# Two-layer graph network on one core: the last layernorm's scale and shift moved to ScalarE, and the order of the steady steps rewritten on four engines

## The chip, the cores and the metric

One core of a Trainium2 chip (trn2) runs the whole kernel in one launch. The metric is the device time of that launch in microseconds. Before the change it is 2925.93 us, the median of three runs (2925.61 to 2926.91).

## The reference

The input is `x`, 64 graphs of 256 nodes with 512 features, and one adjacency matrix of 256 by 256 for all of them. Each graph goes through two layers:

```python
# layer 0: graph convolution, residual, layernorm
mi, mj = x @ Wi.T, x @ Wj.T                       # Wi, Wj: halves of W
h = layernorm(x + deg * (mi + b) + adj @ mj)
# layer 1: masked attention with 8 heads of 64, residual, layernorm
q, k, v = h @ Wq.T + bq, h @ Wk.T + bk, h @ Wv.T + bv
p = softmax(where(adj == 0, -inf, q @ k.T / 8))
out = layernorm(h + (p @ v) @ Wo.T + bo)          # (z - mean) / sqrt(var + eps)
```

## The kernel before

Every matrix product is made in split precision: an operand is kept as a rounded high part and a low part (`..._hi`, `..._lo`), and a product is three passes, high by high, low by high, high by low. ScalarE (ACT) makes most high parts as copies; VectorE (DVE) and GpSimd (POOL) make the low parts by a subtraction.

The graphs are software-pipelined. One step `b` (63 of them, then `last_step`) runs the attention of graph `b`, the first layer and the q, k, v products of graph `n = b + 1`, the output projection `y` and last layernorm of graph `b - 1`, and the preparation of `x` of graph `b + 2`. The order within a step is written out by hand, once for each engine, in five functions called `step`; semaphores tie the engines together. Each engine works strictly in its own order, so an instruction whose wait is not fulfilled holds all that stand behind it.

TensorE (PE) goes through a step in this order (L698 to 726): `scores(b, 0)`; seven `first_layer` products U1, Z1, U2, M2, U3, Z2, U4 (L535); the transposes of the probabilities of the first pair of heads; scores of pair 2; `aggregate`; `y(b-1, 0)`, `y(b-1, 1)`; `attend(b, 0)`; `transpose_h(n, 0)`; scores of pair 3; `transpose_h(n, 1)`; `q(n, 0)`, `q(n, 1)`; `attend(b, 1)`; `k(n, 0)`, `k(n, 1)`; `v(n, 0)`; `attend(b, 2)`; `v(n, 1)`; `attend(b, 3)`. Matmuls written by the common helper all carry line L498 and are told apart by their tiles: `av<-pT` is attend, `proj<-mj,wk` is k, `proj<-wo` is y (hT lies in the storage of mj, so h's parts read as `mj_hi`, `mj_lo`).

The probabilities of a pair of heads `g` go this way: `maxima_of_head` on VectorE (L1043), `exponentials` on ScalarE (L825), `inverse_sums` on VectorE (L1054), then the first head is scaled by `normalise_even` on ScalarE (L834) and the second by `normalise_odd` on GpSimd (L391). Pair 0 is transposed by TensorE. Pairs 1 to 3 are transposed in 32 by 32 blocks by `flip` on VectorE (L1074) and then sent by `move` on the SyncE queue to DRAM (`bounce`, L280) and back in four transfers (`pT_raw`, L285); `p_high` on ScalarE (L856) and `p_low` (two of them, L400 on GpSimd, the second one of pair 3 L1078 on VectorE) split them for `attend(b, g)`. `pT_hi` is one buffer for all pairs, so `p_high(b, g)` waits for `attend(b, g - 1)`; `flip(b, g)` also waits for it.

The layernorms run as `norm_stats` (L1134), `norm_mean` (L1140) on VectorE, `root` on GpSimd (L415, L418: variance plus epsilon, to the power of -1/2), and `norm_apply` on VectorE (L1145, two instructions, one for each half of the rows, which count up `normed`). The one of `h` is waited for by `transpose_h` and by `sum_x`, the four additions of GpSimd on the next `x` (L349 to L354); the one of the output is waited for by the store on the SyncE queue. Other names below: `o_low_part` (L862), the copy of attend's lower half out of PSUM on ScalarE; `o_sum` (L1088) on VectorE, `o_high` (L869) on ScalarE and `split_o` (L423) on GpSimd, which prepare attend's result for `y`; `add_bias` (L395), `x_low` (L368) and `residual` (L409) on GpSimd.

Of the kernel before, what the change touches and what calls it, by code (L numbers as in the profile page):

```python
# [32 lines left out]
P = 128  # L33
# [8 lines left out]
def build(nc, x, xT, adj, adjT, w0T, b0, wqT, wkT, wvT, woT, bq, bk, bv, bo, out):  # L42
# [33 lines left out]
    with ExitStack() as ctx:  # L76
# [92 lines left out]


# [52 lines left out]
        normed = {k: sem(f"normed_{k}") for k in ("h", "out")}  # L223

# [118 lines left out]
        def _(pool):  # L343
# [110 lines left out]
            def step(b, parity, y_=True, ahead=True):  # L454
                n = b + 1
                if y_: split_o(b - 1, 3)
# [3 lines left out]
                mj_low(n, 1)  # L460
                normalise_odd(b, 2)
                root("h", n)
# [3 lines left out]
                if ahead: sum_x(b + 2)  # L466
                p_low(b, 2, 0)
                p_low(b, 2, 1)
                if ahead: add_bias(b + 2, parity)
                if y_: root("out", b - 1)  # L470
# [3 lines left out]
                split_o(b, 0)  # L474
                split_o(b, 1)
                split_o(b, 2)
                residual(n, 1 - parity, stored=y_)
# [18 lines left out]
        def _(pe):  # L496
# [201 lines left out]
            def step(b, parity, y_=True, ahead=True):  # L698
# [16 lines left out]
                transpose_h(n, 0, 1 - parity)  # L715
                scores(b, 1, only=3)
                transpose_h(n, 1, 1 - parity)
                q(n, 0)
                q(n, 1)
                attend(b, 1)  # L720
# [44 lines left out]
        def _(act):  # L765
# [91 lines left out]

            def o_low_part(b, g, first=False):
# [12 lines left out]
            def step(b, parity, y_=True, ahead=True):  # L871
                n = b + 1
                if y_: v_high(b, 0)
                if y_: o_low_part(b - 1, 3)
# [5 lines left out]
                if y_: o_high(b - 1, 3)  # L880
                exponentials(b, 0)
                normalise_even(b, 1)
                mj_high(n, 0)
                normalise_even(b, 0)
                mj_high(n, 1)
                mj_high(n, 2)
                pt_high(b, 0, 0, not y_)
                exponentials(b, 2)
                pt_high(b, 0, 1, not y_)
                normalise_even(b, 2)  # L890
                o_low_part(b, 0, not y_)
                hT_high(n, 0)
                hT_high(n, 1)
                p_high(b, 1)
                exponentials(b, 3)
                normalise_even(b, 3)
                o_high(b, 0, not y_)
                q_high(n, 0)
                o_low_part(b, 1)
                p_high(b, 2)  # L900
                q_high(n, 1)
                k_high(n, 0)
                if ahead: x_high(b + 2, 0)
                if ahead: x_high(b + 2, 1)
                o_high(b, 1)
                k_high(n, 1)
                o_low_part(b, 2)
                p_high(b, 3)
                o_high(b, 2)
# [47 lines left out]
            def last_step(b):  # L957
# [24 lines left out]
                o_high(b, 1)  # L982
                o_high(b, 2)
                o_low_part(b, 3)
                o_high(b, 3)

            steps(act, step, last_step)


# [392 lines left out]
```

## Time and profile before

| | |
|---|---|
| median of the runs | 2925.93 us |
| profiled execution | 2926.99 us |
| its span in the profile | 2925.2 us |
| granted clock of TensorE, mean | 0.996 |
| busy: TensorE, VectorE, ScalarE, GpSimd | 97%, 77%, 64%, 64% |
| DMA, mean rate | 105 GB/s |

The span is the time from the first to the last instruction of the profiled execution. Busy time of TensorE is modelled from the starts of its matmuls. In a timeline, each row is an instruction or a run of like ones (`x2`): start, duration, engine, line, operation, tiles; in brackets stands how long the engine was idle before it and what released it.

### The profile page before, as it was taken

How to read it: one execution, taken by the hardware profiler on the slowest of the kernel's cores; microseconds unless marked ns; L12 is line 12 of the kernel's file. 1: busy time of each engine (PE TensorE's matmuls, PEld its weight loads, DVE VectorE, ACT ScalarE, POOL GpSimd, SP SyncE). 2: the span in 40 equal slices, each digit the busy share in tenths (PEclk: the TensorE clock that was granted, in tenths of full speed). 3: DMA queues.
4: the chain of work that ended last, by engine and by line, in shares of the span. 5: the costliest groups of instructions: out<-in, count | busy, mean ns of one | idle time of the engine just before them, and what ended most of it. 6: DMA issues, size and time to landing. Idle time of an engine off the chain costs nothing.

```text
span 2925.2 us, 59805 instructions
## 1 busy us (share of the span) xinstructions
PE 2845.6 (97%) x18584; PEld 2457.2 (84%) x18584; DVE 2258.0 (77%) x5774; ACT 1871.2 (64%) x4874; POOL 1883.9 (64%) x1794
## 2 busy tenths in 40 slices
PE   6999999999999999999999999999999999999997
PEld 5888888888888888888888888888888888888886
DVE  7687777777877877778778777777787787777776
ACT  4666666666666666666666666666666666666665
POOL 5667666576676675665766766657667667666573
PEclk9999999999999999999999999999999999999999
DMA  4333333333333333333233333333333332333321
GB/s 137 109 102 102 115 100 108 108 98 111 107 100 112 103 100 110 105 108 105 96 115 102 104 110 103 105 108 103 112 101 100 115 100 100 115 100 108 107 92 60
DMA packets 282405, 306.72 MB, mean 105 GB/s; under 512 B 18817, under 2 KB 214913, under 8 KB 282369
## 3 DMA queue, kind: packets, MB, share of 16 engines
q1 hardware_dynamic: 282368, 306.26, 32.1%
q8 instruction: 19, 0.31, 0.0%
q14 instruction: 18, 0.14, 0.0%
HBM read 173.55 MB, written 132.64 MB: 105 GB/s over the span
## 4 chain that ended last, share of the span: by engine, by line
POOL 36%; issue 31%; PE 23%; DVE 7%; POOLq 1%; ACT 0%; DMA 0%; DVEq 0%; SPq 0%
PE proj L535 12%; POOL pT_lo L400 10%; POOL xb L395 5%; PE proj L498 4%; POOL probs L391 4%; POOL xs_lo L368 3%; PE attn L660 3%; POOL oT_lo L423 3%; DVE hb L1145 3%; POOL hb L409 3%; POOL mj_lo L379 2%; PE av L498 2%; POOL xs_raw L352 2%; POOL xs_raw L349 1%; DVE pT_lo L1078 1%
## 5 line engine op out<-in xcount | busy, mean ns | idle before, releaser
L400 POOL TENSOR_TENSOR pT_lo<-pT_raw,pT_hi 128x512 fp32r<-128x512 f32 x315 | 403.3, 1297 | 402.7 <-ACT pT_hi L856 402.7
L825 ACT ACTIVATE probs<-probs,row_min 128x256 f32<-128x256 f32 x1024 | 509.0, 499 | 225.5 <-DVE row_min L1043 222.9
L391 POOL TENSOR_TENSOR probs<-probs,row_inv 128x512 f32<-128x512 f32 x256 | 266.9, 1043 | 434.1 <-DVE row_inv L1054 434.1
L1043 DVE CUSTOM_DVE_ANT_0 probs<-attn,mask_add 128x256 f32<-128x256 f32 x1024 | 375.9, 418 | 41.8 <-PE attn L660 39.8
L862 ACT COPY o_part<-av 64x512 f32<-64x512 f32 x256 | 149.6, 584 | 395.1 <-PE av L498 389.1
L535 PE MATMUL proj<-wji_hi,xs_hi 128*128 128x512 f32 x896 | 363.4, 406 | 14.7 <-DVE wji_lo L1222 10.8
L535 PE MATMUL proj<-wji_hi,xs_lo 128*128 128x512 f32 x896 | 355.6, 397 | 0.0
L535 PE MATMUL proj<-wji_lo,xs_hi 128*128 128x512 f32 x896 | 355.6, 397 | 0.0
L1074 DVE STREAM_TRANSPOSE probs<-probs 128x1024 f32<-128x1024 f32 x189 | 234.7, 1242 | 114.5 <-PE av L498 114.5
L616 PE MATMUL proj<-mj_hi,wq_hi 128*128 128x256 f32 x1024 | 293.4, 286 | 11.3 <-DVE mj_lo L997 11.3
L1145 DVE TENSOR_SCALAR hb<-hb,mean_var_out,rstd_out 128x512 f32<-128x512 f32 x128 | 156.4, 1261 | 188.1 <-POOL rstd_out L418 188.0
L368 POOL TENSOR_TENSOR xs_lo<-xs_raw,xs_hi 128x768 fp32r<-128x768 f32 x126 | 295.9, 2349 | 0.2
L616 PE MATMUL proj<-mj_hi,wq_lo 128*128 128x256 f32 x1024 | 288.6, 282 | 0.0
L616 PE MATMUL proj<-mj_lo,wq_hi 128*128 128x256 f32 x1024 | 288.2, 281 | 0.0
L498 PE MATMUL av<-pT_hi,v_both 128*128 128x256 f32 x1016 | 258.7, 287 | 30.0 <-DVE pT_lo L1078 25.9
L498 PE MATMUL proj<-mj_hi,wk_lo 128*128 128x256 f32 x1024 | 287.7, 281 | 0.0
L498 PE MATMUL proj<-mj_hi,wk_hi 128*128 128x256 f32 x1024 | 287.6, 281 | 0.0
L498 PE MATMUL proj<-mj_lo,wk_hi 128*128 128x256 f32 x1024 | 287.3, 281 | 0.0
L1088 DVE SCALAR_TENSOR_TENSOR oT<-av,bv_cols,o_part 64x256 f32<-64x256 f32 x512 | 242.9, 474 | 17.0 <-ACT o_part L862 13.4
L834 ACT ACTIVATE probs<-probs,row_inv 128x256 f32<-128x256 f32 x512 | 232.1, 501 | 36.0 <-DVE row_inv L1054 36.0
L498 PE MATMUL av<-pT_lo,v_both 128*128 128x256 f32 x1016 | 252.3, 282 | 0.0
L498 PEld LDWEIGHTS av<-pT_hi,v_both 128*128 128x128 f32 x1016 | 191.2, 188 | 62.8 <-issue 53.0
(126 smaller groups left out, 8611.2 us busy)
## 6 DMA issues: line engine op xcount, KB each, us to landing
bounce<-probs SPq DMA_DIRECT2D x189, 512.0 KB, 2.6
pT_raw<-bounce SPq DMA_DIRECT2D x756, 128.0 KB, 3.0
xs_raw<-in_xT SPq DMA_DIRECT2D x64, 512.0 KB, 4.1
xb<-in_x SPq DMA_DIRECT2D x64, 512.0 KB, 3.4
out<-hb SPq DMA_DIRECT2D x64, 512.0 KB, 2.8
w_raw<-in_w0T SPq DMA_DIRECT2D x8, 256.0 KB, 5.6
stage<-in_wqT SPq DMA_DIRECT2D x1, 1024.0 KB, 10.6
stage<-in_wkT SPq DMA_DIRECT2D x1, 1024.0 KB, 12.5
```

Source lines behind the costliest of these rows:

```text
L368: pool.tensor_tensor(xs_lo[:, blocks, :, :], xs_raw[:, blocks, :, :], xs_hi[:, blocks.start - 1:blocks.stop - 1, :, :].bitcast(F32), ALU.s ...
L391: pool.tensor_tensor(e, e, inv, ALU.mult).then_inc(norm_odd_done, 1)
L400: pool.tensor_tensor(pT_lo[:, g % 2, :, :, i, :, :], pT_raw[:, g % 2, :, :, i, :, :], pT_hi[:, :, :, i, :, :].bitcast(F32), ALU.subtract). ...
L498: return pe.matmul(dst, lhsT, rhs, start=start, stop=stop)
L535: last = pe.matmul(proj[bank_][:, :], a[:, c, :], w[:, c, :, :].rearrange("p k o -> p (k o)"), start=(start and j == 0), stop=(j == len(te ...
L616: last = pe.matmul(dst[:, c, :], w[:, kk, cols], h[:, kk, :], start=(part == 0 and c == 0 and kk == 0 and j == 0), stop=(part == 1 and kk ...
L825: last = nc.scalar.activation(e, e, ACT.Exp, bias=row_min[:, g % 2, s:s + 1], scale=-1.0, accum_out=row_sum[:, g % 2, s:s + 1])
L834: last = nc.scalar.activation(e, e, ACT.Copy, scale=row_inv[:, g % 2, r:r + 1])
L1043: last = V.tensor_tensor_reduce(out=out_, in0=in_, in1=mask_, scale=1.0, scalar=MIN_CEILING, op0=ALU.add, op1=ALU.min, accum_out=row_min[: ...
L1074: V.transpose(both, both).then_inc(flip_done, 1)
L1088: last = V.scalar_tensor_tensor(out=oT[i * HALF:(i + 1) * HALF, g, :], in0=av[0:HALF, i * N:(i + 1) * N], scalar=bv_cols[:, 2 * g + i:2 * ...
L1145: V.tensor_scalar(row(r), row(r), mean_var[which][:, r, 0:1], rstd[which][:, r:r + 1], ALU.subtract, ALU.mult).then_inc(normed[which], 1)
```

## The change

The scale and shift of the last layernorm leave VectorE in all steps: VectorE's `norm_shift` computes `shift = -mean * rstd` for both row halves in one small instruction, and ScalarE's new `norm_out` computes `rstd * z + shift` in two instructions of 128 by 512. Only the last graph keeps `norm_apply`. `norm_mean` of the output waits for the earlier `norm_out`, which reads `rstd` and `shift`. Besides, the orders of `step` on GpSimd, TensorE, ScalarE and VectorE are rewritten. SyncE's is as before.

```diff
 # GpSimd, step
-                if y_: split_o(b - 1, 3)
                 normalise_odd(b, 1)
                 normalise_odd(b, 0)
                 mj_low(n, 0)
                 mj_low(n, 1)
+                if y_: split_o(b - 1, 3)
+                root("h", n)
                 normalise_odd(b, 2)
-                root("h", n)
+                if ahead: sum_x(b + 2)
                 p_low(b, 1, 0)
                 p_low(b, 1, 1)
                 normalise_odd(b, 3)
-                if ahead: sum_x(b + 2)
                 p_low(b, 2, 0)
+                if y_: root("out", b - 1)
+                if ahead: add_bias(b + 2, parity)
                 p_low(b, 2, 1)
-                if ahead: add_bias(b + 2, parity)
-                if y_: root("out", b - 1)
+                split_o(b, 0)
                 if ahead: x_low(b + 2, 0)
                 p_low(b, 3, 0)
                 if ahead: x_low(b + 2, 1)
-                split_o(b, 0)
                 split_o(b, 1)
+                residual(n, 1 - parity, stored=y_)
                 split_o(b, 2)
-                residual(n, 1 - parity, stored=y_)
 # TensorE, step
                 transpose_h(n, 0, 1 - parity)
+                transpose_h(n, 1, 1 - parity)
                 scores(b, 1, only=3)
-                transpose_h(n, 1, 1 - parity)
                 q(n, 0)
+                attend(b, 1)
                 q(n, 1)
-                attend(b, 1)
 # ScalarE
+            def norm_out(n, parity):
+                act.wait_ge(shift_done, n + 1)
+                for r in range(R):
+                    nc.scalar.activation(hb[:, parity, r, :], hb[:, parity, r, :], ACT.Identity, bias=shift[:, r:r + 1],
+                                         scale=rstd["out"][:, r:r + 1]).then_inc(normed["out"], 1)
...
                 mj_copy(n, U2)
-                if y_: o_high(b - 1, 3)
                 exponentials(b, 0)
                 normalise_even(b, 1)
+                if y_: o_high(b - 1, 3)
+                normalise_even(b, 0)
                 mj_high(n, 0)
-                normalise_even(b, 0)
                 mj_high(n, 1)
                 mj_high(n, 2)
                 pt_high(b, 0, 0, not y_)
+                pt_high(b, 0, 1, not y_)
                 exponentials(b, 2)
-                pt_high(b, 0, 1, not y_)
                 normalise_even(b, 2)
                 o_low_part(b, 0, not y_)
                 hT_high(n, 0)
+                p_high(b, 1)
                 hT_high(n, 1)
-                p_high(b, 1)
                 exponentials(b, 3)
+                o_low_part(b, 1)
+                if ahead: x_high(b + 2, 0)
+                o_high(b, 0, not y_)
                 normalise_even(b, 3)
-                o_high(b, 0, not y_)
                 q_high(n, 0)
-                o_low_part(b, 1)
+                q_high(n, 1)
                 p_high(b, 2)
-                q_high(n, 1)
                 k_high(n, 0)
-                if ahead: x_high(b + 2, 0)
-                if ahead: x_high(b + 2, 1)
                 o_high(b, 1)
+                if y_: norm_out(b - 1, 1 - parity)
                 k_high(n, 1)
                 o_low_part(b, 2)
                 p_high(b, 3)
+                if ahead: x_high(b + 2, 1)
                 o_high(b, 2)
...
                 o_high(b, 3)
+                norm_out(b - 1, 0)
 # VectorE
             def norm_mean(which, n):
+                if which == "out" and not (type(n) is int and n == 0):
+
+                    dve.wait_ge(normed["out"], R * n)
+                    dve.nop(nofuse=True)
...
+            def norm_shift(n):
+                dve.wait_ge(rstd_done["out"], n + 1)
+                V.scalar_tensor_tensor(out=shift[:, :], in0=mean_var["out"][:, :, 0], scalar=-1.0, in1=rstd["out"][:, :],
+                                       op0=ALU.mult, op1=ALU.mult).then_inc(shift_done, 1)
...
                 inverse_sums(b, 1)
-                l0_sum(n, M2, other)
+                l0_sum(n, U3, other)
                 inverse_sums(b, 0)
-                l0_sum(n, U3, other)
                 l0_sum(n, Z2, other)
+                l0_sum(n, U4, other)
                 flip(b, 1)
-                l0_sum(n, U4, other)
                 maxima_of_head(b, 2, 0)
+                pt_low(b, 0, 0)
+                agg_sum(n, 0, other)
                 maxima_of_head(b, 2, 1)
-                agg_sum(n, 0, other)
-                pt_low(b, 0, 0)
                 agg_sum(n, 1, other)
                 norm_stats("h", n, 0, read["agg"], h_row[other])
-                inverse_sums(b, 2)
                 norm_stats("h", n, 1, read["agg"], h_row[other])
                 norm_mean("h", n)
+                if y_: y_sum(b - 1, 0, other)
+                inverse_sums(b, 2)
                 pt_low(b, 0, 1)
-                if y_: y_sum(b - 1, 0, other)
                 norm_apply("h", n, h_row[other])
                 if y_: y_sum(b - 1, 1, other)
                 flip(b, 2)
...
                 inverse_sums(b, 3)
+                flip(b, 3)
+                if y_: norm_stats("out", b - 1, 0, read["y"], hb_row[other])
+                q_low(n, 0)
                 if y_: norm_stats("out", b - 1, 1, read["y"], hb_row[other])
-                flip(b, 3)
-                q_low(n, 0)
+                if y_: norm_mean("out", b - 1)
                 o_sum(b, 1)
-                if y_: norm_mean("out", b - 1)
                 q_low(n, 1)
                 k_low_half(n, 0)
-                if y_: norm_apply("out", b - 1, hb_row[other])
+                if y_: norm_shift(b - 1)
                 o_sum(b, 2)
                 p_low(b, 3, 1)
                 k_low_half(n, 1)
```

At the head of a step, ScalarE now copies `o_low_part(b-1, 3)` before `v_high(b, 0)`, and VectorE does `o_sum(b-1, 3)` before `v_low(b, 0)` and `v_low(b, 1)` one head's maxima later.

## Rows read from the trace of the kernel before

**Rows 1.** The page: the span, and busy time of each engine

```profile
span 2925.2 us, 59805 instructions
PE 2845.6 (97%) x18584; PEld 2457.2 (84%) x18584; DVE 2258.0 (77%) x5774; ACT 1871.2 (64%) x4874; POOL 1883.9 (64%) x1794
```

**Rows 2.** Waits of TensorE over the span: total us, times, longest us

```profile
PE av L498 <- DVE pT_lo L1078: 25.9, 63, 0.4
PE proj L616 <- DVE mj_lo L997: 11.3, 63, 0.6
```

**Rows 3.** Windows view, one steady step: length, busy us of PE, PEld, DVE, ACT, POOL

```profile
1406.88:1451.68 44.80, 44.21 (x293) 38.26 (x291) 34.76 (x90) 28.95 (x77) 29.39 (x30) 1.00 0.32 105
```

**Rows 4.** Timeline of TensorE in that step: start us, duration us, what

```profile
1427.15 0.60 PE L588 MATMUL proj<-ident,xb 128*128 128x128 f32 x4
...
1429.42 0.36 PE L616 MATMUL proj<-mj_hi,wq_hi 128*128 128x256 f32 x1 [0.17 <-DVE mj_lo L997]
...
1435.18 0.28 PE L498 MATMUL av<-pT_hi,v_both 128*128 128x256 f32 x1
...
1436.14 0.28 PE L498 MATMUL proj<-mj_hi,wk_hi 128*128 128x256 f32 x1
...
1448.10 0.39 PE L498 MATMUL proj<-wv_lo,mj_hi 128*128 128x512 f32 x1
1448.91 0.38 PE L498 MATMUL av<-pT_hi,v_both 128*128 128x256 f32 x1 [0.42 <-DVE pT_lo L1078]
```

**Rows 5.** Timeline of VectorE in that step

```profile
1417.79 0.47 DVE L1114 SCALAR_TENSOR_TENSOR xb<-proj,deg,xb 128x256 f32<-128x256 f32 x1
...
1420.68 0.69 DVE L1120 TENSOR_TENSOR xb<-proj,xb 128x512 f32<-128x512 f32 x1 [0.32 <-PE proj L498]
...
1423.92 0.25 DVE L1140 BATCH_NORM_AGGREGATE mean_var_h<-stats_h 128x2 f32<-128x6 f32 x2
...
1425.33 1.00 DVE L1145 TENSOR_SCALAR xb<-xb,mean_var_h,rstd_h 128x512 f32<-128x512 f32 x2
...
1427.35 1.25 DVE L1074 STREAM_TRANSPOSE probs<-probs 128x1024 f32<-128x1024 f32 x1 [0.25 <-PE av L498]
1428.58 0.69 DVE L997 TENSOR_TENSOR mj_lo<-proj,mj_hi 128x512 fp32r<-128x512 f32 x1
...
1444.09 2.05 DVE L1145 TENSOR_SCALAR hb<-hb,mean_var_out,rstd_out 128x512 f32<-128x512 f32 x1 [3.04 <-POOL rstd_out L418]
...
1447.51 1.26 DVE L1078 TENSOR_TENSOR pT_lo<-pT_raw,pT_hi 128x512 fp32r<-128x512 f32 x1
```

**Rows 6.** Timeline of GpSimd in that step

```profile
1423.32 1.04 POOL L391 TENSOR_TENSOR probs<-probs,row_inv 128x512 f32<-128x512 f32 x1 [4.91 <-DVE row_inv L1054]
...
1424.59 0.70 POOL L418 TENSOR_TENSOR rstd_h<-var_eps_h,power_cols 128x2 f32<-128x2 f32 x1
1430.47 2.55 POOL L400 TENSOR_TENSOR pT_lo<-pT_raw,pT_hi 128x512 fp32r<-128x512 f32 x2 [5.17 <-ACT pT_hi L856]
...
1435.28 0.74 POOL L349 TENSOR_TENSOR xs_raw<-xs_raw 128x256 f32<-128x256 f32 x1
...
1438.19 1.29 POOL L400 TENSOR_TENSOR pT_lo<-pT_raw,pT_hi 128x512 fp32r<-128x512 f32 x1
...
1444.02 1.84 POOL L368 TENSOR_TENSOR xs_lo<-xs_raw,xs_hi 128x768 fp32r<-128x768 f32 x1
1446.93 1.30 POOL L400 TENSOR_TENSOR pT_lo<-pT_raw,pT_hi 128x512 fp32r<-128x512 f32 x1 [1.07 <-ACT pT_hi L856]
```

**Rows 7.** Timeline of ScalarE at attend 2's end; then its scaling group's mean ns

```profile
1445.74 0.58 ACT L862 COPY o_part<-av 64x512 f32<-64x512 f32 x1 [2.83 <-PE av L498]
...
L834 ACT ACTIVATE probs<-probs,row_inv 128x256 f32<-128x256 f32 x512 | 232.1, 501 | 36.0 <-DVE row_inv L1054 36.0
```

**Rows 8.** SyncE's queue in that step, then the page's DMA issues, us to landing

```profile
1422.26 2.55 SPq L285 DMA_DIRECT2D pT_raw<-bounce  x4
...
bounce<-probs SPq DMA_DIRECT2D x189, 512.0 KB, 2.6
```

More of the change, by code:

```diff
@@ L168, in build @@
         rstd = {k: sb(f"rstd_{k}", [P, R]) for k in ("h", "out")}
+        shift = sb("shift", [P, R])
         adj_i = xb[:, 1, 0, :].bitcast(I32)
@@ L223, in build @@
         normed = {k: sem(f"normed_{k}") for k in ("h", "out")}
+        shift_done = sem("shift_done")
         def probs_row(g, i, r, tail):
@@ L872, in step @@
                 n = b + 1
+                if y_: o_low_part(b - 1, 3)
                 if y_: v_high(b, 0)
-                if y_: o_low_part(b - 1, 3)
                 if y_: v_high(b, 1)
@@ L1149, in step @@
                 n, other = b + 1, 1 - parity
+                if y_: o_sum(b - 1, 3)
                 if y_: v_low(b, 0)
-                if y_: o_sum(b - 1, 3)
                 maxima_of_head(b, 1, 0, not y_)
@@ L1154, in step @@
                 l0_sum(n, U1, other)
+                maxima_of_head(b, 0, 0, not y_)
                 if y_: v_low(b, 1)
-                maxima_of_head(b, 0, 0, not y_)
                 maxima_of_head(b, 0, 1, not y_)
@@ L1159, in step @@
                 l0_sum(n, U2, other)
+                l0_sum(n, M2, other)
                 inverse_sums(b, 1)
-                l0_sum(n, M2, other)
+                l0_sum(n, U3, other)
                 inverse_sums(b, 0)
-                l0_sum(n, U3, other)
                 l0_sum(n, Z2, other)
+                l0_sum(n, U4, other)
                 flip(b, 1)
-                l0_sum(n, U4, other)
                 maxima_of_head(b, 2, 0)
+                pt_low(b, 0, 0)
+                agg_sum(n, 0, other)
                 maxima_of_head(b, 2, 1)
-                agg_sum(n, 0, other)
-                pt_low(b, 0, 0)
                 agg_sum(n, 1, other)
                 norm_stats("h", n, 0, read["agg"], h_row[other])
-                inverse_sums(b, 2)
                 norm_stats("h", n, 1, read["agg"], h_row[other])
                 norm_mean("h", n)
+                if y_: y_sum(b - 1, 0, other)
+                inverse_sums(b, 2)
                 pt_low(b, 0, 1)
-                if y_: y_sum(b - 1, 0, other)
                 norm_apply("h", n, h_row[other])
@@ L1183, in step @@
                 hT_low(n, 1)
-                if y_: norm_stats("out", b - 1, 0, read["y"], hb_row[other])
                 maxima_of_head(b, 3, 1)
@@ L1334, in last_step @@
                 o_sum(b, 3)
-                norm_apply("out", b - 1, hb_row[0])
+                norm_shift(b - 1)
             steps(dve, step, last_step)
```

## The prediction

> **What bounds the kernel now.** I read the page first: TensorE is busy for 97% of the span, every other engine for at most 77% [rows 1]. So a change on the other engines can only give back, or add to, TensorE's gaps. The view of waits names them: of the waits that come back in every step, one is at `attend(b, 3)` for `p_low(b, 3, 1)` and one is at `q(n, 0)` for `hT_low` [rows 2]. The windows view gives one steady step, 1406.88 to 1451.68: 44.80 us, of which TensorE is busy for 44.21 [rows 3]. All times below belong to this step. The busy time hides a little: at `attend(b, 3)` the last v matmul starts at 1448.10 and the next one at 1448.91, where the v matmuls follow each other after 0.23 (the last twelve take 2.79), and the first matmul after the gap lasts 0.38 in place of 0.28 [rows 4]. So this gap costs 0.58, and 0.10 for starting anew, about 0.7 a step; the one at q costs about 0.3. With some 62 steps the first is worth 42 us, and both are the most that can be won.
>
> **What holds attend 3.** The chain starts where attend 2 ends: ScalarE copies `o_low_part` at 1445.74, having been idle for 2.83 [rows 7]; `p_high(b, 3)` follows; GpSimd's `p_low(b, 3, 0)` runs 1446.93 to 1448.23 and VectorE's `p_low(b, 3, 1)` from 1447.51 to 1448.77 [rows 5, 6]; TensorE starts 0.14 later, 1448.91. VectorE's part ends 0.54 behind GpSimd's. That is no chance: the output's apply shows the same. Its first instruction started at 1444.09, 0.07 after GpSimd's `x_low` (1444.02 to 1445.86), and took 2.05, so it ended at 1446.14, 0.28 after GpSimd; the two instructions for `h`, with GpSimd idle, took 1.00 together [rows 5, 6]. An instruction of VectorE of this kind that starts while GpSimd is at work waits for GpSimd's to end.
>
> The Trainium skill, page "SBUF — State Buffer", section "Who interferes with whom", says this as a rule: VectorE in a two-port mode, or with two SBUF inputs, and GpSimd exclude each other, and whichever starts first holds the port for its whole instruction. By that rule, the trace agrees with 2.05 against about 0.5. With the lock the walk below gives +0.42 a step, without it 0.
>
> **The normalisation.** Removed from VectorE: two instructions of the output's apply. Where it stood, it ended before `o_sum(b, 2)`, and the `p_low(b, 3, 1)` behind that started 0.58 after GpSimd's had started and ended with it anyway [rows 5, 6]. VectorE was not what ended last: to start earlier would not let it end earlier, as the port is GpSimd's from 1446.93. Gain 0. Added to VectorE: `norm_shift`, one instruction on 2 elements a row (bound 0 to 0.25, the aggregation of two such columns [rows 5]; I take 0.1), in VectorE's idle time. Added to ScalarE: two instructions of 512 elements a row. No row shows this form; the 256-element scaling takes 0.50 [rows 7], so each lies between 0.50 and 1.00, and I take 0.7, 1.4 in all. It stands ahead of `k_high(n, 1)`, `o_low_part(b, 2)` and `p_high(b, 3)`, so a late shift would hold attend 3. The cover is the idle 2.83 [rows 7]; the shift is moved forward with `root` and `norm_mean`. Carried on as below, it is there about 1.3 before it would decide. Cost 0. The new wait of `norm_mean` is on the `norm_out` of the step before, long over; what is queued behind it is `o_sum(b, 1)`. Cost 0. The store on SyncE gets its data earlier and nobody waits for it; at the very end `norm_apply` of the last graph stays. Cost 0.
>
> **The order, walked along the step.** Up to 1417.79 both orders meet the same TensorE rows: `v_low`, the sums and the halves of mj keep 0.2 or more before TensorE needs them (for instance `v_low(b, 1)` ends 0.2 before M2). `flip(b, 1)` moves behind the U4 sum: 1417.79 + 0.39 + 1.24 = 1419.42 in place of 1417.55. On VectorE this is absorbed by its idle time: flip, `maxima(2, 0)` 0.70 and `pt_low` 0.60 end at about 1420.65, and `agg_sum` is released by TensorE at 1420.68 as before [rows 5]. Of its transfers: the first was sent at 1417.57 beside the load of the next x and took until 1422.26, when the four loads back are issued; alone one takes 2.6 [rows 8]. Sent at 1419.45 it lands at 1422.1 to 1423, and `p_high(b, 1)` starts over 1 us after its data. Cost 0, and 0.1 at worst.
>
> From 1420.68 to the apply at 1425.33 VectorE's new sequence differs by `maxima(2, 1)`, 0.70, in place of `pt_low(b, 0, 0)`, 0.60. It was ready at 1425.26, so now at 1425.36. GpSimd's order turns: `root("h")` first. The mean ends at 1424.17 [rows 5], now 0.02 later; the two instructions of root start 0.08 and 0.35 behind, so rstd ends at 1425.24 (it was 1425.29 [rows 6]) and `normalise_odd(b, 2)`, ready since 1424.9, starts at 1425.21. It takes 1.04 [rows 6]: until 1426.25. So it starts 0.15 ahead of the apply and has the port. The apply then ends as the output's did: first part 0.28 behind GpSimd, second 0.46 later, 1426.99 in place of 1426.33. `transpose_h` needs it 0.14 before 1427.15 [rows 4]: just met, 0 to 0.1. `y_sum` and `flip(b, 2)` follow, the flip from 1427.51 in place of 1427.35, `hT_low` ends at 1429.37 and q starts at 1429.51 in place of 1429.42 [rows 4, 5]. The turned transpose and scores 3 don't help here: q waits for `hT_low(n, 0)` either way.
>
> **Where the new gap is.** `attend(b, 1)` now stands between q's halves. From q to attend 1 it was 5.76 for two halves [rows 4], so one takes 2.91 with its start, and attend 1 is due at 1429.51 + 2.91 = 1432.42. It needs both `p_low(b, 1)`, and `sum_x` has been put ahead of them. `sum_x` needs the apply: start 1426.99 + 0.08 = 1427.07. It occupies 1438.19 - 1435.28 = 2.91 [rows 6]. The two `p_low` take 2.55 [rows 6]: 1429.98 to 1432.53. TensorE starts 0.14 later, if GpSimd signals as VectorE does: 1432.67. That is a wait of 0.25, and 0.10 for starting anew.
>
> **The sum.** Attend 1 and q's second half end at 1432.67 + 0.10 + 0.96 (attend, 1435.18 to 1436.14 [rows 4]) + 2.83 = 1436.56, in place of 1436.14: +0.42. From there on k, v, attend 2 are as before if their inputs come in time. Walked with the durations of GpSimd's seven rows from 1438.19 to 1446.93 [rows 6] and VectorE's rows beside them, `q_low`, `p_low(b, 2, 1)` and GpSimd's readiness for `p_low(b, 3, 0)` are each about 0.25 ahead. Attend 3's chain hangs on attend 2's end and keeps its gap of 0.58. A steady step takes 45.22 in place of 44.80, and 62 of them 26 us. Against the profiled execution's 2926.99 (span 2925.2 and 1.8 around it, 0.04% above the median) that is 2953.0; from the median, 2952.0. I predict 2952.
>
> Bounds: the wait at attend 1 is a difference of two sums of some ten terms, each good to 0.02 to 0.05, so 0.1 to 0.5 with the start anew, and the q start adds 0 to 0.1: +0.25 to +0.65 a step, 2941 to 2966. If one of the covers of 0.25 is gone too, another 0.3 at the most comes on top.
>
> **The rivals.**
> 1. No change: VectorE's apply gets the port first, or `normalise_odd` doesn't hold it. Then it ends at 1426.4, `sum_x` starts at 1426.5 and `p_low` ends at 1431.9 at the latest, before attend 1 is due at 1432.33. Step 44.80, 2926. Against it: GpSimd's lead of 0.15, where 0.07 was enough at 1444.02; for it: the lead is a difference of small terms. Decides at a lead of 0. Chance 0.15.
> 2. Faster: the change does what the removal suggests. VectorE, free of the apply, ends `p_low(b, 3, 1)` with `p_high`, and attend 3 starts right after v: 0.7 a step, 2884, or part of it. It decides if VectorE's `p_low` can run beside GpSimd's. Against it: `p_low(b, 3, 1)` ending 0.54 behind GpSimd's in every step, with a steady wait of 0.4 at TensorE 63 times [rows 2]. Chance 0.08.
> 3. Slower by more: a cover of 0.25 fails, at `attend(b, 2)` (GpSimd's `add_bias` now lies ahead of `p_low(b, 2, 1)`) or at attend 3 (`split_o(b, 0)` ahead of `x_low`), or `norm_out` comes late: 0.8 to 1.1 a step, 2975 to 2994. Chance 0.13.
>
> **How the numbers follow.** The forecast has 0.64. A difference under 0.2%, 6 us, is about what a measurement of this kernel can't tell from none. Faster 0.08; same 0.15 and 0.01 of the forecast's lower edge, 0.16; slower 0.76. The range must leave out no more than 0.2: from 2925, which takes in the first rival, to 2968, above the forecast's upper bound; it leaves out the second and nearly all of the third rival.
>
> **What would show it.** In the profile of the changed kernel: a new wait of TensorE at `av` for GpSimd's `pT_lo` (L400's successor), 0.1 to 0.25, some 60 times; the wait for VectorE's `pT_lo` at attend 3 unchanged at 0.4; `h`'s apply with one instruction of about 1.15 in place of 0.54, started behind `normalise_odd`; the step at 45.2; ScalarE's `norm_out` at about 0.7 each and its `o_low_part` still released by TensorE. I am wrong if the apply is still 1.00 for both, if `p_low(b, 1)` ends before q's first half, or if attend 3's wait shrinks.

## The result, and the profile after

The changed kernel takes 2956.68 us, the median of four runs (2955.58 to 2958.48), where the kernel before, run beside it, takes 2926.42 (2925.61 to 2926.98). The ratio is 1.0104, with a 95% interval of 1.0087 to 1.0122: about 1% slower. The forecast was 2952, with a range of 2925 to 2968. The profiled execution took 2958.48 us.

The page of the kernel after has the span and the engines' busy times. They answer to [rows 1]:

```profile
span 2956.7 us, 59931 instructions
PE 2857.2 (97%) x18584; PEld 2466.5 (83%) x18584; DVE 2198.7 (74%) x5711; ACT 1946.4 (66%) x5000; POOL 1876.1 (63%) x1794
```

VectorE lost 59 us of work, and ScalarE took on 75. TensorE's matmuls are the same 18584, and its span got 31.5 longer. Busy time tells nothing of the loss: TensorE has 97% in both.

The windows view places it. Its columns are the stretch, its length, the busy time of PE, PEld, DVE, ACT and POOL with the number of instructions, the granted clock (a share of full speed), the DMA share and GB/s. These rows are of the kernel before: its first four steps, the steps from the fifth on, and the last step with the tail.

```profile
9.31:197.89 188.58, 170.04 (x1048) 144.86 (x1048) 140.51 (x309) 107.81 (x255) 116.27 (x95) 0.96 0.34 111
197.89:2839.64 2641.75, 2607.14 (x17112) 2254.39 (x17110) 2052.89 (x5252) 1711.89 (x4485) 1733.32 (x1653) 1.00 0.32 105
2839.64:2925.20 85.56, 68.39 (x428) 57.92 (x426) 58.22 (x160) 47.26 (x132) 33.52 (x39) 0.93 0.16 56
```

The same three stretches of the kernel after, and the steady step that answers to [rows 3]:

```profile
10.30:199.91 189.61, 170.46 (x1048) 144.84 (x1048) 139.36 (x307) 110.00 (x259) 116.47 (x96) 0.96 0.32 108
199.91:2868.44 2668.53, 2615.71 (x17112) 2261.36 (x17110) 1996.68 (x5193) 1781.99 (x4603) 1726.10 (x1653) 1.00 0.31 104
2868.44:2956.70 88.26, 71.02 (x428) 60.29 (x426) 56.31 (x158) 50.17 (x136) 32.75 (x38) 0.89 0.16 54
1421.21:1466.44 45.23, 44.33 (x293) 38.35 (x291) 33.74 (x89) 30.16 (x79) 29.24 (x30) 1.00 0.31 104
```

The middle stretch holds 59 steps and grew by 26.8 us: 0.454 a step. What lies ahead of the first step grew by 1.0, the first four steps by 1.0, the last by 2.7. One steady step, from 1421.21, has 45.23 in place of 44.80. Its TensorE rows, at the places of [rows 4]:

```profile
1443.79 0.36 PE L619 MATMUL proj<-mj_hi,wq_hi 128*128 128x256 f32 x1 [0.38 <-DVE mj_lo L1008]
...
1446.48 0.28 PE L619 MATMUL proj<-mj_hi,wq_lo 128*128 128x256 f32 x1
1446.59 0.28 PE L619 MATMUL proj<-mj_lo,wq_hi 128*128 128x256 f32 x1
...
1446.98 0.39 PE L501 MATMUL av<-pT_hi,v_both 128*128 128x256 f32 x1
...
1463.66 0.38 PE L501 MATMUL av<-pT_hi,v_both 128*128 128x256 f32 x1 [0.41 <-DVE pT_lo L1089]
```

The new gap stands between 1446.59 and 1446.98, q's last matmul and the first of `attend(b, 1)`: 0.39 from start to start where 0.11 is the pace, and 0.39 for the first matmul in place of 0.28. No bracket names it. The profile models a matmul's end as 0.28 after its start. So of the idle 0.27 (0.39 less the pace) the last matmul's tail hides some 0.16, and neither a bracket nor the view of waits names the 0.11 that is left. The gap has to be read from the starts.

The view of waits, with its columns as in [rows 2], has only these two of every step:

```profile
PE av L501 <- DVE pT_lo L1089: 26.1, 63, 0.5
PE proj L619 <- DVE mj_lo L1008: 23.8, 63, 0.6
```

The first is as before (25.9). The second doubled, from 11.3 to 23.8, and is nearly empty of meaning: q starts 22.58 into the step, where it was 22.54. The wait looks longer because scores 3, which stood between the two transposes, now stands behind both and ends sooner; the input that q waits for comes 0.04 later.

VectorE and GpSimd around the apply of `h`, the places of [rows 5] and [rows 6]:

```profile
1439.67 1.65 DVE L1165 TENSOR_SCALAR xb<-xb,mean_var_h,rstd_h 128x512 f32<-128x512 f32 x2
...
1445.71 0.96 DVE L1099 SCALAR_TENSOR_TENSOR oT<-av,bv_cols,o_part 64x256 f32<-64x256 f32 x2
...
1456.77 1.01 DVE L1159 SCALAR_TENSOR_TENSOR shift<-mean_var_out,rstd_out 128x2 f32<-128x2 f32 x1
```

```profile
1439.54 1.04 POOL L394 TENSOR_TENSOR probs<-probs,row_inv 128x512 f32<-128x512 f32 x1
1441.48 0.73 POOL L352 TENSOR_TENSOR xs_raw<-xs_raw 128x256 f32<-128x256 f32 x1 [0.90 <-DVE xb L1165]
...
1444.38 2.54 POOL L403 TENSOR_TENSOR pT_lo<-pT_raw,pT_hi 128x512 fp32r<-128x512 f32 x2
...
1455.33 2.43 POOL L398 TENSOR_TENSOR xb<-xb,deg_b 128x1024 f32<-128x1024 f32 x1
```

`normalise_odd(b, 2)` starts at 1439.54, the apply 0.13 behind it, and the apply takes 1.65 in place of 1.00. `sum_x` waits for it until 1441.48; `p_low(b, 1)` follows, ends at 1446.92, and TensorE starts 0.06 later. That is the forecast's chain, link for link:

| into the step | forecast | after |
|---|---|---|
| `normalise_odd(b, 2)` starts | 18.33 | 18.33 |
| apply of `h` ends | 20.11 | 20.11 |
| `sum_x` starts | 20.19 | 20.27 |
| q starts | 22.63 | 22.58 |
| `p_low(b, 1, 1)` ends | 25.65 | 25.71 |
| `attend(b, 1)` starts | 25.79 | 25.77 |
| length of the step | 45.22 | 45.23 |

On ScalarE, the two halves of `norm_out` stand in one row of the timeline (they and the shift, as groups of the lines view, in the second fence):

```profile
1457.81 1.52 ACT L864 ACTIVATE hb<-hb,shift,rstd_out 128x512 f32<-128x512 f32 x2 [2.21 <-DVE shift L1159]
1460.50 0.58 ACT L871 COPY o_part<-av 64x512 f32<-64x512 f32 x1 [0.44 <-PE av L501]
```

```profile
L864 ACT ACTIVATE hb<-hb,shift,rstd_out 128x512 f32<-128x512 f32 x126 | 95.9, 809 | 135.7 <-DVE shift L1159 135.7
L1159 DVE SCALAR_TENSOR_TENSOR shift<-mean_var_out,rstd_out 128x2 f32<-128x2 f32 x63 | 61.5, 977 | 0.0
```

`norm_out` takes 0.81 each, and `o_low_part(b, 2)` behind it is still released by TensorE, so it costs nothing on ScalarE. The shift of two elements a row takes 0.98 on average: in this step GpSimd's `add_bias` ran from 1455.33 to 1457.76, and the shift, started at 1456.77, ended 0.02 after it. The last of the 63 runs while GpSimd is idle (2941.28 to 2944.63), and takes 0.16:

```profile
2944.14 0.16 DVE L1159 SCALAR_TENSOR_TENSOR shift<-mean_var_out,rstd_out 128x2 f32<-128x2 f32 x1
```

### The profile page after: what moved, and what is told of

Its sections match the earlier page's. It is cut to its first block, busy times and chain, and to the rows that moved or that the text cites. A ratio compares the mean times of both kernels' runs of the same rounds, so it can differ in the third digit from the quotient of the medians.

```text
span 2956.7 us, 59931 instructions
## 1 busy us (share of the span) xinstructions
PE 2857.2 (97%) x18584; PEld 2466.5 (83%) x18584; DVE 2198.7 (74%) x5711; ACT 1946.4 (66%) x5000; POOL 1876.1 (63%) x1794
## 4 chain that ended last, share of the span: by engine, by line
PE 58%; DVE 20%; issue 9%; POOL 7%; ACT 4%; DVEq 0%; POOLq 0%; DMA 0%; SPq 0%; ACTq 0%
PE proj L538 21%; PE proj L501 19%; PE av L501 7%; PE proj L619 7%; POOL pT_lo L403 5%; PE attn L663 4%; DVE xb L1165 3%; DVE probs L1054 3%; DVE pT_lo L1089 3%; DVE stats_h L1145 3%; ACT pT_hi L859 2%; DVE pT_lo L1071 2%; DVE xb L1131 1%; POOL xs_raw L355 1%; DVE probs L1085 1%
## 5 line engine op out<-in xcount | busy, mean ns | idle before, releaser
L1054 DVE CUSTOM_DVE_ANT_0 probs<-attn,mask_add 128x256 f32<-128x256 f32 x1024 | 383.2, 416 | 1.7 <-PE attn L663 1.3
L619 PE MATMUL proj<-mj_hi,wq_hi 128*128 128x256 f32 x1024 | 294.2, 287 | 23.8 <-DVE mj_lo L1008 23.8
L501 PE MATMUL av<-pT_hi,v_both 128*128 128x256 f32 x1016 | 266.5, 295 | 36.4 <-DVE pT_lo L1089 26.1
L371 POOL TENSOR_TENSOR xs_lo<-xs_raw,xs_hi 128x768 fp32r<-128x768 f32 x126 | 283.1, 2246 | 10.5 <-ACT xs_hi L844 10.4
L538 PEld LDWEIGHTS proj<-wji_hi,xs_hi 128*128 128x128 f32 x896 | 168.8, 188 | 72.9 <-DVE wji_lo L1242 14.1
```

The source lines that it names most:

```text
L371: pool.tensor_tensor(xs_lo[:, blocks, :, :], xs_raw[:, blocks, :, :], xs_hi[:, blocks.start - 1:blocks.stop - 1, :, :].bitcast(F32), ALU.s ...
L501: return pe.matmul(dst, lhsT, rhs, start=start, stop=stop)
L538: last = pe.matmul(proj[bank_][:, :], a[:, c, :], w[:, c, :, :].rearrange("p k o -> p (k o)"), start=(start and j == 0), stop=(j == len(te ...
L619: last = pe.matmul(dst[:, c, :], w[:, kk, cols], h[:, kk, :], start=(part == 0 and c == 0 and kk == 0 and j == 0), stop=(part == 1 and kk ...
L1054: last = V.tensor_tensor_reduce(out=out_, in0=in_, in1=mask_, scale=1.0, scalar=MIN_CEILING, op0=ALU.add, op1=ALU.min, accum_out=row_min[: ...
```

## The experiments

The kernel before, run beside each group, took between 2926.4 and 2929.1, so kernels are compared by their ratio to the one beside them. "Step" is the mean or a single steady step, from the windows view. Runs with one execution have no ratio, and are read by their step.

| label | what | us, runs | ratio to before (95%) | step |
|---|---|---|---|---|
| before | | 2926.42, 4 | | 44.78 |
| after | | 2956.68, 4 | 1.0104 (1.0087 to 1.0122) | 45.23 |
| e1_norm_only | normalisation alone | 2932.35, 10 | 1.0017 (1.0007 to 1.0027) | 44.77 |
| e2_order_only | order alone | 2965.33, 4 | 1.0132 (1.0115 to 1.0149) | 45.39 |
| e3_short_odd2 | after, the lock taken away | 2945.96, 1 | | 45.04 |
| e4_sumx_back | after, `sum_x` behind `p_low` | 2946.54, 4 | 1.0062 (1.0045 to 1.0079) | 45.05 |
| e5_root_first | before, the lock alone | 2929.37, 10 | 1.0004 (0.9994 to 1.0013) | 44.80 |
| e6_attend1_between | before, attend 1 moved alone | 2981.22, 1 | | 45.61 |
| e7_osum_ahead | e4, `o_sum(b, 0)` earlier | 2969.88, 4 | 1.0137 (1.0122 to 1.0153) | 45.44 |
| w1_split_low | e1, `p_low(b, 3)` shared anew | 2918.19, 6 | 0.9967 (0.9954 to 0.9979) | 44.54 |
| w2_split_low_vector | the same on before | 2915.19, 5 | 0.9954 (0.9940 to 0.9967) | 44.55 |
| w3_hT_first | w2, `hT_high` earlier | 2909.17, 5 | 0.9931 (0.9917 to 0.9944) | 44.45 |

### The two halves of the change, one at a time

**e1_norm_only**: before's order; the shift in place of the apply, `norm_out` at the end of ScalarE's step.

```diff
                 o_high(b, 2)
+                if y_: norm_out(b - 1, 1 - parity)
...
                 k_low_half(n, 0)
-                if y_: norm_apply("out", b - 1, hb_row[other])
+                if y_: norm_shift(b - 1)
                 o_sum(b, 2)
                 p_low(b, 3, 1)
```

> The order of before is kept; only the output's scale and shift move to ScalarE: norm_shift stands in the place of the apply on VectorE, norm_out behind o_high(b, 2) at the end of ScalarE's step. My theory: the apply was not what ended last at attend 3, VectorE's p_low(b, 3, 1) waits for GpSimd's to end either way, so the steady step stays at 44.78 and the time at 2926 (2923 to 2929), with the wait of TensorE for pT_lo at attend 3 still 0.4. The rival (the second of the prediction): VectorE, free of the apply, has p_low(b, 3, 1) ready with p_high, the wait goes, the step is up to 0.7 shorter: down to 2884.

Measured: 2932.35, ratio 1.0017. The step and the wait at attend 3, in the windows view and the view of waits:

```profile
1406.77:1451.53 44.76, 44.18 (x293) 38.24 (x291) 34.19 (x89) 30.37 (x79) 29.32 (x30) 1.00 0.32 105
```

```profile
PE av L500 <- DVE pT_lo L1088: 25.9, 63, 0.5
```

A VectorE free of the apply left the wait at attend 3 at 25.9, as it was in [rows 2]. So in the old order the apply cost nothing, and rival 2, with its 2884, is refuted: in the kernel after, too, the wait is still there, at 26.1. The 4.8 us on top, above the range expected, are not of the steps. In the last step the late `norm_out` delays the store, `residual` waits 3.05 for it, `split_o` comes late, and TensorE waits 5.35 for `oT_lo`, where the kernel before waits 2.30 at this place. These are GpSimd's and TensorE's rows of the timeline:

```profile
2886.20 2.49 POOL L411 TENSOR_TENSOR hb<-xb,bo_rows 128x512 f32<-128x512 f32 x2 [3.05 <-DMA out<-hb]
```

```profile
2889.43 0.80 PE L500 MATMUL proj<-wo_hi,oT_hi 128*128 128x512 f32 x1 [5.35 <-POOL oT_lo L425]
```

That is 3.05 more, and comes from where I put `norm_out`; I hadn't counted it in what I expected. In the profiled execution the last stretch is 6.3 longer than before's (91.88 in place of 85.56). The other 3 go with a mean granted clock of 0.88 there in place of 0.93; whether the change brings the lower clock stays open, as for the kernel after below.

**e2_order_only**: after, with the output's `norm_apply` back on VectorE and no `norm_out`.

```diff
                 k_low_half(n, 0)
-                if y_: norm_shift(b - 1)
+                if y_: norm_apply("out", b - 1, hb_row[other])
                 o_sum(b, 2)
```

> The new orders are kept; the output's normalisation goes back to VectorE, norm_apply in the place of norm_shift, norm_out and its two places gone. My theory: all of the loss is the order's, step 45.23 and 2957 as with the change (2954 to 2960): the apply starts at about 35.6 us into the step, waits for GpSimd's add_bias to end at 36.6 and is over by 37.4, 2.5 before o_sum(b, 2) is wanted. The rival: the new work on ScalarE (two instructions of 0.8) holds something, and without it the time falls towards 2926.

Measured: 2965.33, 8 us above what I expected. The wait at attend 3 grew: view of waits, then the step.

```profile
PE av L501 <- DVE pT_lo L1087: 34.1, 63, 0.6
```

```profile
1424.94:1470.33 45.39, 44.37 (x292) 38.29 (x290) 35.59 (x90) 28.77 (x77) 29.74 (x30) 1.00 0.30 104
```

VectorE's apply, then GpSimd beside it:

```profile
1460.52 2.70 DVE L1163 TENSOR_SCALAR hb<-hb,mean_var_out,rstd_out 128x512 f32<-128x512 f32 x2
```

```profile
1461.44 1.49 POOL L403 TENSOR_TENSOR pT_lo<-pT_raw,pT_hi 128x512 fp32r<-128x512 f32 x1
1462.89 0.91 POOL L426 TENSOR_TENSOR oT_lo<-oT,oT_hi 128x256 fp32r<-128x256 f32 x1
1463.76 1.85 POOL L371 TENSOR_TENSOR xs_lo<-xs_raw,xs_hi 128x768 fp32r<-128x768 f32 x1
1465.57 1.30 POOL L403 TENSOR_TENSOR pT_lo<-pT_raw,pT_hi 128x512 fp32r<-128x512 f32 x1
```

The exclusion works in both directions. GpSimd holds the apply (2.70 for two halves, 1.00 when alone), and the apply holds GpSimd: `p_low(b, 2, 1)` takes 1.49 where the same form takes 1.29 to 1.30, `split_o` 0.91 where it takes 0.73. `x_low` ends late by about that, and `p_low(b, 3, 0)` starts 40.63 into the step, where in the kernel after it starts at 40.47. That 0.16 reaches TensorE at attend 3. So in the new order the move to ScalarE is worth 0.16 a step, 8 to 9 us by medians and by ratios, and the order alone costs 37.8.

### What lies behind the wait at attend 1

**e3_short_odd2**: after; `normalise_odd(b, 2)` scales 2 of each 32 columns, so GpSimd is done before the apply starts. The rest of that head's probabilities stays without its scale.

```diff
+                    if g == 2:
+                        e = e[:, :, :, 0:2]
+                        inv = inv[:, :, :, 0:2]
                 pool.tensor_tensor(e, e, inv, ALU.mult)
```

> The changed kernel, but normalise_odd of pair 2 scales 2 of each 32 columns only (the second head of pair 2 is left mostly unscaled), so GpSimd leaves the port some 0.9 us earlier; order and waits are the changed kernel's. My theory: h's apply then takes 1.00 for both instructions, in place of 1.6, and ends at 19.45 into the step; sum_x starts at 19.53, the second p_low(b, 1) ends at 25.0, attend 1 starts without a wait at 25.46: step 44.80, about 2929. The rival (sum_x ahead of p_low costs by itself, the port plays no part): step 45.2, 2957.

Measured: 2945.96, well above the 2929 expected. VectorE's apply, GpSimd's instruction before it, and the step:

```profile
1432.94 0.99 DVE L1168 TENSOR_SCALAR xb<-xb,mean_var_h,rstd_h 128x512 f32<-128x512 f32 x2
```

```profile
1432.80 0.24 POOL L397 TENSOR_TENSOR probs<-probs,row_inv 128x32 f32<-128x32 f32 x1
```

```profile
1414.45:1459.48 45.03, 44.29 (x293) 38.39 (x291) 33.36 (x89) 30.17 (x79) 28.45 (x30) 1.00 0.30 105
```

With GpSimd out of the way the apply takes 0.99 for both halves. `p_low(b, 1, 1)` ends 25.09 into the step, 0.6 earlier. But attend 1 starts at 25.64, not at the 25.5 at which q is done, and the step is 45.04: the lock is 0.19 of the 0.45, some 11 us. Something else holds attend 1 after that.

**e4_sumx_back**: after; `sum_x` goes behind `p_low(b, 1)`, as before, and `x_high(b + 2, 0)` behind `normalise_even(b, 3)` for it. The lock stays.

```diff
                 normalise_odd(b, 2)
-                if ahead: sum_x(b + 2)
                 p_low(b, 1, 0)
                 p_low(b, 1, 1)
+                if ahead: sum_x(b + 2)
```

> The changed kernel, with sum_x put behind p_low(b, 1, 1) on GpSimd, and x_high(b + 2, 0), which needs it, behind normalise_even(b, 3) on ScalarE. My theory: the apply of h is still held to about 1.15 + 0.53, q still starts 0.04 late, but p_low(b, 1) ends at 24.9 and attend 1 starts without a wait: step 44.82 to 44.88, 2929 to 2933. If the wait at attend 1 isn't what the change costs, the step stays at 45.2.

Measured: 2946.54, ratio 1.0062, again above the range expected. GpSimd's `p_low`, VectorE's `o_sum(b, 0)`, then TensorE:

```profile
1437.33 2.53 POOL L403 TENSOR_TENSOR pT_lo<-pT_raw,pT_hi 128x512 fp32r<-128x512 f32 x2 [2.87 <-ACT pT_hi L859]
```

```profile
1439.59 0.96 DVE L1099 SCALAR_TENSOR_TENSOR oT<-av,bv_cols,o_part 64x256 f32<-64x256 f32 x2
```

```profile
1440.47 0.28 PE L619 MATMUL proj<-mj_lo,wq_hi 128*128 128x256 f32 x1
1440.70 0.36 PE L501 MATMUL av<-pT_hi,v_both 128*128 128x256 f32 x1
```

`p_low` ends at 1439.86, 0.84 before attend 1 starts. `o_sum(b, 0)` ends at 1440.55, and attend 1 starts 0.15 after it, as `attend(b, 1)` writes into the bank that `o_sum(b, 0)` reads (semaphore `av_read`). e3 shows the same: `o_sum` ends 25.48 into the step, attend 1 starts at 25.64. The forecast had never walked this second input. It was no limit in the old order, where attend 1 came half a q, 2.8 us, later.

**e7_osum_ahead**: e4, with `o_sum(b, 0)` ahead of `maxima_of_head(b, 3, 1)` on VectorE, to test that reading.

```diff
                 hT_low(n, 1)
-                maxima_of_head(b, 3, 1)
                 o_sum(b, 0, not y_)
+                maxima_of_head(b, 3, 1)
```

> e4_sumx_back, with o_sum(b, 0) ahead of maxima_of_head(b, 3, 1) on VectorE. With sum_x moved back the step was 45.05 and not 44.85, though p_low(b, 1) ended at 24.80: attend 1 started at 25.63, 0.15 after o_sum(b, 0) had ended (25.48). My new theory: attend 1 has a second input, the semaphore av_read of o_sum(b, 0), hidden in the changed kernel by the later p_low. With o_sum(b, 0) 0.7 earlier attend 1 starts when it is due, at 25.50 to 25.53, as does not start anew: step 44.83 to 44.92, 2931 to 2936. If something else held it (the scores or q's second half on TensorE itself), the step stays 45.05, 2946.

Measured: 2969.88, far above the forecast. The two first rows are q's last matmul and attend 1's first; the third is attend 2's; then its group in the view of waits:

```profile
1453.53 0.28 PE L619 MATMUL proj<-mj_lo,wq_hi 128*128 128x256 f32 x1
1453.64 0.28 PE L501 MATMUL av<-pT_hi,v_both 128*128 128x256 f32 x1
...
1466.37 0.39 PE L501 MATMUL av<-pT_hi,v_both 128*128 128x256 f32 x1 [0.16 <-POOL pT_lo L403]
```

```profile
PE av L501 <- POOL pT_lo L403: 9.8, 60, 0.2
```

The reading holds: attend 1 follows q after 0.11, at full pace, so `o_sum(b, 0)` was what held it. But the maxima, and with them `exponentials(b, 3)`, come 0.98 later, and the work behind them reaches TensorE at k (about 0.2) and at attend 2, which now waits for GpSimd's `p_low(b, 2, 1)` 60 times. The step got 0.39 longer than e4's. That cover of 0.25 at attend 2 was named in rival 3; here it is gone.

### The lock and the turned matmuls, each alone in the old order

**e5_root_first**: before, with `root("h")` ahead of `normalise_odd(b, 2)`.

```diff
-                normalise_odd(b, 2)
                 root("h", n)
+                normalise_odd(b, 2)
```

> The kernel of before with one pair turned on GpSimd: root(h) ahead of normalise_odd(b, 2). My theory: normalise_odd(b, 2) starts when rstd is out, at about 18.32 into the step, 0.07 ahead of h's apply, which then ends at 20.10 in place of 19.46. sum_x stands far behind here, so only q starts later, by 0.04 to 0.1: step 44.82 to 44.88, 2929 to 2933. If VectorE won the port in spite of starting 0.07 later, the apply would take 1.00 and the time would be 2926.

Measured: 2929.37, ratio 1.0004, and 44.80 a step. GpSimd's row, then VectorE's first half of the apply:

```profile
1426.40 1.04 POOL L391 TENSOR_TENSOR probs<-probs,row_inv 128x512 f32<-128x512 f32 x1
```

```profile
1426.47 1.25 DVE L1145 TENSOR_SCALAR xb<-xb,mean_var_h,rstd_h 128x512 f32<-128x512 f32 x1
```

The lead of GpSimd is only 0.07 here, and the apply's first half takes 1.25 in place of 0.54. The Trainium skill, page "SBUF — State Buffer", section "Who interferes with whom", makes whoever starts first the holder for its whole instruction. The trace agrees: 0.07 is enough, and e2 shows it with GpSimd as the one held. The step grows by no more than 0.02, by which q starts later (22.56 into the step in place of 22.54): the longer apply has cover as long as `sum_x` and attend 1 don't hang on it. The lock alone costs nothing that these ten runs can tell.

**e6_attend1_between**: before, with `attend(b, 1)` between q's halves.

```diff
                 q(n, 0)
-                q(n, 1)
                 attend(b, 1)
+                q(n, 1)
```

> The kernel of before with one change on TensorE: attend(b, 1) between the two halves of q(n). My theory: it is due 2.91 after q's start, at 25.46 into the step, but GpSimd's second p_low(b, 1) ends at 26.14 there, so TensorE waits until 26.29, plus 0.1 for starting anew: the step is 0.93 longer, 45.7, about 2984. Of the view that TensorE's order is free because its work is the same: 2926.

Measured: 2981.22 and 45.61 a step, close to what was expected. GpSimd's `p_low(b, 1)`, then TensorE's first matmul of attend 1:

```profile
1455.79 2.54 POOL L400 TENSOR_TENSOR pT_lo<-pT_raw,pT_hi 128x512 fp32r<-128x512 f32 x2 [5.18 <-ACT pT_hi L856]
```

```profile
1458.38 0.39 PE L498 MATMUL av<-pT_hi,v_both 128*128 128x256 f32 x1 [0.56 <-POOL pT_lo L400]
```

GpSimd sat idle for 5.18 and started when ScalarE's `p_high(b, 1)` was done. The turned matmuls alone cost 0.83 a step. The change's own ScalarE order (`p_high(b, 1)` ahead of `hT_high(n, 1)`) makes `p_low` possible 1.3 earlier: it starts 23.60 into the step here and 22.26 in e4. In the kernel after, `sum_x` ahead of it uses that up.

### Where time can be had

The largest gap of [rows 4], 0.58 at attend 3, comes from GpSimd's and VectorE's halves of `p_low(b, 3)` running one after the other. w1 to w3 share this work anew: GpSimd does a quarter (256 columns), then leaves the port alone until VectorE has done the other three.

**w1_split_low**: e1 with

```diff
+            def p_low_first(b):
+                pool.wait_ge(p_hi_done, 2 * (3 * b + 2) + 1)
+                pool.tensor_tensor(pT_lo[:, 1, 0, :, 0, :, :], ...)
...
                 if ahead: x_low(b + 2, 0)
-                p_low(b, 3, 0)
+                p_low_first(b)
+                pool.wait_ge(p_split[3], 3 * (b + 1))
                 if ahead: x_low(b + 2, 1)
...
                 o_sum(b, 2)
+                p_low_second(b)
                 p_low(b, 3, 1)
```

`p_low_second` is the other half of `p_low(b, 3, 0)`, on VectorE, and `attend(b, 3)` now waits for three parts in place of two.

> e1_norm_only, with the work ahead of attend 3 shared out anew: of p_low(b, 3, 0) GpSimd makes the first half (256 columns) and VectorE the second ahead of p_low(b, 3, 1), and GpSimd waits with x_low(b + 2, 1) until all three are done, so that the port is free. My theory: GpSimd's half ends at 40.76 into the step in place of 41.32, VectorE's two at about 41.05 and 41.6, attend 3 starts at 41.75 in place of 42.03: step 44.5, 2903 to 2912. If the two instructions of VectorE are slower than 0.3 and 0.6, or the later x_low delays the next step, nothing is gained or the time is over 2926.

Measured: 2918.19, ratio 0.9967, and 44.54 a step, with 12.0 in place of 25.9 at attend 3. The time is above the range expected, for I had left out e1's loss of 5 us in its last step: 62 steps at 0.23 are 14, less 5 is the 9.7 measured.

**w2_split_low_vector** does it on the kernel before, with the apply still on VectorE. `root("out", b - 1)` stands ahead of `add_bias` on GpSimd, so that the apply is over before `p_low(b, 3)`.

> The kernel of before with the shared-out low parts of w1_split_low, but the output's normalisation left on VectorE, and root(out) ahead of add_bias on GpSimd so that the apply is over before o_sum(b, 2). My theory: attend 3 starts at 41.77 into the step as in w1_split_low, step 44.54, and the 5 us that w1 and e1 lose in the last step, where the late store held residual, are not lost: 2911 to 2915. If the normalisation on ScalarE was needed for the gain, the step is 44.65 or more, 2919 or more.

Measured: 2915.19, ratio 0.9954, at the upper end of what was expected, with a steady step of 44.55. The normalisation on ScalarE isn't needed for this gain.

**w3_hT_first** is w2 with ScalarE's `hT_high(n, 0)` ahead of `o_low_part(b, 0)`.

```diff
-                o_low_part(b, 0, not y_)
                 hT_high(n, 0)
+                o_low_part(b, 0, not y_)
```

> w2_split_low_vector with hT_high(n, 0) ahead of o_low_part(b, 0) on ScalarE. My theory: q waits for hT_low(n, 0), which waits for hT_high(n, 0) at 21.7; the copy may start at 20.99 in place of 21.07, and VectorE's flip(b, 2) is out of the way at 21.63, so q starts 0.06 to 0.08 earlier: step 44.47, 2907 to 2911. If the flip is what ends last, no gain.

Measured: 2909.17, ratio 0.9931 (0.9917 to 0.9944), the fastest of all: 0.7% faster than before and some 1.7% faster than after. Its `p_low(b, 3)` on GpSimd, then on VectorE (the other half of the first part, and the second part), then TensorE's last v matmul and attend 3, and the wait that is left:

```profile
1437.36 0.74 POOL L405 TENSOR_TENSOR pT_lo<-pT_raw,pT_hi 128x256 fp32r<-128x256 f32 x1 [0.81 <-ACT pT_hi L862]
```

```profile
1437.79 0.59 DVE L1089 TENSOR_TENSOR pT_lo<-pT_raw,pT_hi 128x256 fp32r<-128x256 f32 x1
1438.30 0.68 DVE L1084 TENSOR_TENSOR pT_lo<-pT_raw,pT_hi 128x512 fp32r<-128x512 f32 x1
```

```profile
1438.53 0.39 PE L504 MATMUL proj<-wv_lo,mj_hi 128*128 128x512 f32 x1
1439.12 0.38 PE L504 MATMUL av<-pT_hi,v_both 128*128 128x256 f32 x1 [0.20 <-DVE pT_lo L1084]
```

```profile
PE av L504 <- DVE pT_lo L1084: 11.4, 58, 0.2
```

VectorE's 512 columns take 0.68 with GpSimd quiet, where they took 1.26 in [rows 5]. From the last v matmul to attend 3 it is now 0.59, where it was 0.81. q starts 22.43 into the step, 0.11 earlier, and the wait for `hT_low`, 11.3 us in [rows 2], is no longer listed among the steady ones.

## Why the prediction was right, and where it wasn't

- **The sum.** Forecast: 62 steps at +0.42 from one wait at attend 1 and a later q, 26 us, 2952. Measured: 59 steps at +0.454, 26.8, and 1.0 in the first four steps. The mechanism and its size are as written: lock, apply of 1.65, `sum_x` behind it, `p_low`, attend 1. Of the 0.03 more a step, 0.02 is in the step before, whose mean is 44.78 and not the 44.80 of the one that was walked. In the profiled executions the growth of 31.5 is 5.5 above the forecast's 26: 1.8 in the steps, 1.0 ahead of the first, 2.7 in the last stretch. By the medians the miss is 4.7. The 2.7 go with a mean granted clock of 0.89 of full speed in the last stretch in place of 0.93, a mean over parts at 2.4 and parts at 1.2 GHz. e5, whose last step is the code of before, has 87.86 us at 0.89 there; e2, whose last step differs from after's in the normalisation and in little else, 85.70 at 0.93. TensorE's listed waits in the last stretch add up to 9.3 in both before and after. So this term can't be put down to the change by these traces, and stays open.
- **"Gain 0" for the removed apply** held for the order in which it was priced (e1: the wait at attend 3 25.9, the step 44.77). It was carried over to the new order without being priced there, and that failed: e2 against after shows 0.16 a step, 8 to 9 us. The walk was of the kernel without the apply, so the sum is untouched, but its two terms, +26 for the order and 0 for the normalisation, were each off: +38 and -9. The apply would have held GpSimd, which I had only looked at the other way round.
- **`norm_out` at no cost** held in the steps: 0.81 each against the 0.7 estimated, both inside the bounds of 0.50 to 1.00, and ScalarE still waits for TensorE behind it. The Trainium skill, page "ScalarE: Activation LUTs", section "What ACT_TABLE_LOAD costs", has a fixed part and 0.833 ns a column, with some 93 ns more for a second pointer; worked out for 512 columns that is about 0.80, an estimate with which the 0.81 agrees.
- **`norm_shift` at 0.1** was wrong by a factor of ten: 0.98 mean, outside the bound of 0 to 0.25. I had bounded it by an instruction that wasn't beside GpSimd's, and left out of the count the very lock on which the rest of the forecast stands; where GpSimd was idle it took 0.16, inside the bound. It cost nothing only because VectorE and ScalarE both had idle time there: of the 1.3 forecast as cover behind `norm_out`, 0.44 was left, ScalarE's idle time ahead of `o_low_part(b, 2)`. The cover was wide enough for the error; the price was not right.
- **Attend 1 waits for `p_low` alone**: half of the truth. `o_sum(b, 0)` stands 0.14 behind it as the next limit (attend 1 at 25.77 in the kernel after, at 25.63 in e4). With `p_low`'s delay gone the step still has +0.25 to +0.27 (e3, e4), and without `o_sum`'s too the gap is gone (e7), but others open. The forecast gave the full 0.35 to one cause; undoing that cause would give back only 0.18.
- **What would show it.** The apply, the step, `norm_out` and attend 3's wait came as listed. The new wait in the view of waits did not: it hides under the modelled end of q's last matmul. Whoever looked for it in that view alone would have called the forecast wrong.
- **The signal from GpSimd to TensorE** took 0.05 to 0.06, not 0.14. `sum_x` and the two `p_low` end 0.06 later than walked. The two nearly cancel, and the 25.79 against 25.77 for attend 1 is better than its terms.
- **The rivals.** Rival 1, that VectorE gets the port first, needed a lead of 0; it was 0.13, and e5 shows that 0.07 is enough. Rival 2 is refuted by e1. Rival 3's mechanism didn't come in the kernel after, but did as soon as something was moved by a microsecond (e7) or the apply stayed (e2).

## What to carry to other kernels

Price a removed instruction in the order that it will be missing from, and by what it does to the engine it shares a port with, in both directions. Behind the wait that comes last, look up the one that comes second: what a cure gives is the distance between the two. Two engines that exclude each other on the last piece of work ahead of a matmul are better off with one of them done quickly and then held back, as w2 and w3 show: that, and not moving 0.5 us instructions away, took time out of this kernel.

## What was new about the hardware

A VectorE instruction on two elements a row took 0.98 us on average with GpSimd at work beside it, and 0.16 with GpSimd idle. TensorE started 0.06 after GpSimd's instruction ended, but 0.14 to 0.15 after VectorE's ([rows 4], e4). The first matmul after an idle 0.11 to 0.4 took 0.36 to 0.39 in place of 0.28, and the second started 0.22 behind it in place of 0.12 (attend 1 in the kernel after), so short gaps cost more than their own length.
